# Adaptive-norm and top-2 expert layers: 256 dense tokens instead of 512, four sorted groups, tile results scattered as they come

### What does this kernel compute?

```python
# layer 0, after the pooling: every expert, gated by thresholded logits
h = gelu_tanh(einsum('bld,ehd->bleh', x, w1) + b1)
y = einsum('bleh,edh->blde', h, w2) + b2.T
x = x_in + einsum('blde,ble->bld', y, gates)
# layer 1: adapter and norm per batch row, then the top 2 of 8
x2 = norm(x + relu(x @ W1[lang] + b1[lang]) @ W2[lang] + b2[lang]) * gamma[lang] + beta[lang]
xn = norm(x2) * g + b
w, idx = top_k(softmax(xn @ gate_w), 2); w = w / w.sum()
cw = sum(w * one_hot(idx))
h = gelu(einsum('bld,edh->eblh', xn, w1) + b1)
out = einsum('ble,ebld->bld', cw, einsum('eblh,ehd->ebld', h, w2) + b2) + x2
return x + out
```

### What was edited?

- `GROUPS` holds three groups of 512 tokens and two of 256. The first four (1792 tokens, 14 blocks) are sorted, the last one (`OWN`) is dense. A layer-0 step of a 256-token group has two units, each of two chunks side by side in one bank, so layer 0 has 128 units as before.
- The tiles come in two parts. The tables of the first `TE` = 5 pair tiles are made after three groups, by the rows that are full by then; those of the other 9 pairs and 7 singles after the fourth group. Together there are 35 tile units.
- The fourth group's middle chain has places of its own (`FAST`), from unit 117.7 to the scatter at 131.2; the sixth tile's first unit is 138.
- The last stage is 8 experts on 256 tokens, 16 units, all with f16 splits; its weighted sum is kept in SBUF (`own_out`).
- A row of the sorted buffer carries its destination and its weight ahead of its values. A tile's output is multiplied by the weights and scattered by GpSimd to a buffer in token order (`give_back`), one indirect DMA for each 128 rows; 6 output buffers instead of 3. At the end plain DMAs load it (`load_back`), GpSimd adds the two shares of each token, and PE transposes them and adds the expert biases. The 24 indirect gathers, their weighting on DVE, the separate bias matmuls and the round trip of the weights through DRAM are gone.

```diff
-NG = 4
+GROUPS = [(0, 512), (512, 512), (1024, 512), (1536, 256), (1792, 256)]
+NG = len(GROUPS)
+OWN = NG - 1
...
-NP = GA * 512 * 2 // TS
+EARLY = 2
+TE = -(-(2 * GROUPS[EARLY + 1][0] - E * (TS - 1)) // TS)
 NS1 = E - 1
-PATTERN = "PPSPPSPPSPPSPPSPPSS"
+NP = (2 * TA - 2 * TE) // 2
+NTL = TE + NP + NS1
+PATTERN = "PSPSPPSPPSPSPSPS"
...
-NY = 3
+NY = 6
...
-PLACE = [LATE, MID, MID, {"s1": 5.5, "s2": 7.5, "lg": 17.6, "d": 17.2, "top": 17.8, "e": 19.0, "w": 21.5}]
+FAST = {
+    "h": -0.34, "act_h": -0.57, "xa": 1.03, "stats": 1.26, "rstd": 1.61, "s1": 2.07, "s2": 3.68, "stats2": 5.06, "rstd2": 5.52,
+    "n2": 7.13, "nT": 8.62, "xn": 8.05, "nb": 10.29, "hi": 9.89, "lo": 11.15, "lg": 10.12, "d": 10, "top": 10.23,
+    "rank": 11.73, "e": 11.04, "w": 12.02, "x2T": 5.75, "x2a": 6.09, "cT": 17.25, "scatter": 1.5,
+}
+PLACE = [LATE, MID, MID, FAST,
+         {"s1": 5.5, "s2": 7.5, "lg": 17.6, "d": 17.2, "top": 17.8, "e": 19.0, "w": 21.5, "split": 16.5}]
...
-SHARE, SHARE0, SHARE1 = 0.75, 1.0, 1.0
+SHARE, SHARE0, SHARE1 = 0.8, 1.0, 0.55
...
+            def sp_in(sp):
+                r = tile_number(sp, "sp", i)
+                if i == 0:
+                    sp.wait_ge(t_sc, 16 * 2 * TT[EARLY + 1])
...
+                if i == TE:
+                    sp.wait_ge(t_sc3, 16 * 2 * NTG[OWN - 1])
...
+            def give_back(z):
+                def fn(pool):
+                    pool.wait_ge(t_yo, i + 1)
+                    pool.indirect_dma_start(scy, bass.IndirectOffsetOnAxis(goal[:, i, z:z + 1], 0), yo[:, i % NY, z * D:z * D + D],
+                                            None).then_inc(t_ys[i % NY], 16)
+                return fn
...
+            done = tu[i] + nz - 1 + LAG + AT["yo"]
+            at("dve", done, dve_y)
+            for z in range(nz):
+                at("pool", done + 0.4 + 0.1 * z, give_back(z))
...
+        def load_back(g, k):
+            def fn(sp):
+                if g == 0 and k == 0:
+                    for y in range(NY):
+                        sp.wait_ge(t_ys[y], landed(y, range(NTL)))
+                    sp.wait_ge(s_m2, US)
+                row = k * TOK + GROUPS[g][0]
+                sp.dma_start(yg[:, k, TT[g]:TT[g] + NTG[g], :],
+                             scy[row:row + GROUPS[g][1], :].rearrange("(t p) d -> p t d", p=128)).then_inc(t_yg[g], 16)
+            return fn
+
+        def both(g):
             def fn(pool):
...
+                pool.wait_ge(t_yg[g], 32)
+                a = yg[:, 0, TT[g]:TT[g] + NTG[g], :]
+                pool.tensor_tensor(a, a, yg[:, 1, TT[g]:TT[g] + NTG[g], :], ALU.add).then_inc(t_mo, 1)
+            return fn
```

More of the change, by code:

```diff
@@ L23 @@
 EPS = 1e-5
-GA = 3
-TA = GA * 4
+TOK = GROUPS[OWN][0]
+TA = TOK // 128
+TT = [x // 128 for x, _ in GROUPS]
+NTG = [n // 128 for _, n in GROUPS]
 ZC = 7
 TS = 256
-NP = GA * 512 * 2 // TS
+EARLY = 2
+TE = -(-(2 * GROUPS[EARLY + 1][0] - E * (TS - 1)) // TS)
 NS1 = E - 1
-NTL = NP + NS1
-PATTERN = "PPSPPSPPSPPSPPSPPSS"
-SPARE = (NP - (NP * 2 - E) // 2) * TS + NS1 * 128
-NZ = -(-(E * GA * 512 + SPARE) // (128 * ZC))
-CAP = GA * 512
+NP = (2 * TA - 2 * TE) // 2
+NTL = TE + NP + NS1
+PATTERN = "PSPSPPSPPSPSPSPS"
+assert PATTERN.count("P") == NP and PATTERN.count("S") == NS1
+CAP = TOK
+NZ = -(-(E * CAP + TS) // (128 * ZC))
+ROW = 4 + 2 * D
 WS, XS, HS = 64.0, 16.0, 8.0
@@ L134, in step_order @@
     for p in range(2):
[L135 to L139, removed]
+        out += [(e, g) for g in range(3) for e in (2 * p, 2 * p + 1)]
+    out += [(e, g) for g in range(3) for e in range(4, 8)]
+    for g in (3, 4):
+        out += [(e, g) for e in range(4, 8)] + [(e, g) for e in range(4)]
     return out
@@ L145, with width, units_of, unit0 @@
 WARM = [52, 14, 10, 26]
-SHARE, SHARE0, SHARE1 = 0.75, 1.0, 1.0
+SHARE, SHARE0, SHARE1 = 0.8, 1.0, 0.55
 def build_adaln_ffn(nc, t, out):
     STEPS = step_order()
-    NS0 = 32
-    US = 4 * NS0
+    NS0 = len(STEPS)
+    def width(s):
+        return GROUPS[STEPS[s][1]][1]
+    def units_of(s):
+        return width(s) // 128
+    def unit0(s):
+        return sum(units_of(m) for m in range(s))
+    US = unit0(NS0)
     tu = [US + sum(TILES[m][0] for m in range(i)) for i in range(NTL)]
     UD = US + sum(x[0] for x in TILES)
-    UNITS = [("dense", s, c) for s in range(NS0) for c in range(4)]
+    UNITS = [("dense", s, c) for s in range(NS0) for c in range(units_of(s))]
     UNITS += [("tile", i, h) for i in range(NTL) for h in range(TILES[i][0])]
-    UNITS += [("dense", s, c) for s in range(NS0, NS0 + E) for c in range(4)]
-    SPL0 = [c for c in range(4) if c not in FULL[0]]
-    NF = len(FULL[0])
+    UNITS += [("own", e, h) for e in range(E) for h in range(2)]
+    SPL0 = [c for c in range(4) if c not in FULL]
+    NF = len(FULL)
     NU = len(UNITS)
-    def unit0(s):
-        return 4 * s if s < NS0 else UD + 4 * (s - NS0)
-    RES = [("dense", s) for s in range(NS0)] + [("tile", i) for i in range(NTL)] + [("dense", s) for s in range(NS0, NS0 + E)]
+    def chunks(u):
+        kind, v, c = UNITS[u]
+        if kind != "dense":
+            return list(range(4)) if kind == "tile" and TILES[v][0] == 1 else [2 * c, 2 * c + 1]
+        if units_of(v) == 4:
+            return [c]
+        return list(FULL) if c == 0 else SPL0
+    RES = [("dense", s) for s in range(NS0)] + [("tile", i) for i in range(NTL)] + [("own", e) for e in range(E)]
     res_of = {x: q for q, x in enumerate(RES)}
@@ L170, in last_unit @@
         kind, v = RES[q]
-        return unit0(v) + 3 if kind == "dense" else tu[v] + TILES[v][0] - 1
+        return unit0(v + 1) - 1 if kind == "dense" else tu[v] + TILES[v][0] - 1 if kind == "tile" else UD + 2 * v + 1
     with ExitStack() as ctx:
@@ L235, in build_adaln_ffn @@
         b1f = [sb(f"b1f{i}", [128, 4 * E]) for i in range(2)]
-        b2f = sb("b2f", [E, D])
-        b2T = [sb(f"b2T{i}", [D, E]) for i in range(2)]
+        b2f = sb("b2f", [128, D])
+        b2T = sb("b2T", [D, E])
         xh = sb("xh", [128, 2, N // 2], F16)
@@ L350, in build_adaln_ffn @@
         t_ys = [sem(f"t_ys{i}") for i in range(NY)]
-        t_yg = [sem(f"t_yg{i}") for i in range(TA)]
-        t_mo1 = sem("t_mo1")
+        t_yg = [sem(f"t_yg{g}") for g in range(OWN)]
+        t_cp = [sem(f"t_cp{g}") for g in range(OWN)]
+        t_wt = sem("t_wt")
+        t_id = sem("t_id")
+        t_tk = sem("t_tk")
+        t_sc3 = sem("t_sc3")
+        t_zi = sem("t_zi")
         t_mo = sem("t_mo")
@@ L449, in is_split @@
             kind, v, c = UNITS[u]
-            return kind == "tile" or c not in FULL[STEPS[v][0]]
+            return kind != "dense" or c not in (FULL if units_of(v) == 4 else (0,))
         SPLIT = [is_split(u) for u in range(NU)]
@@ L513, in group_of @@
         def group_of(kind, v):
[L514 to L519, removed]
+            return STEPS[v][1] if kind == "y" else v
+        done0 = {g: max(i for i, (_, k, v) in enumerate(terms) if k == "y" and group_of(k, v) == g) + 1
                  for g in range(NG)}
@@ L617, in fn @@
                     return
[L618 to L627, removed]
-                    pe.wait_ge(m_sp, 1)
-                    a, b_ = xbh[:, :], xbl[:, :]
-                    w_h = w16[:, e * 2048 + c * 128:e * 2048 + c * 128 + 128]
-                    w_l = w16[:, e * 2048 + 1024 + c * 128:e * 2048 + 1024 + c * 128 + 128]
+                if kind == "own":
+                    pe.wait_ge(m_sp, 1)
+                    bank_read(pe, u - 4)
+                    for k in range(2):
+                        off = v * 2048 + (2 * c + k) * 128
+                        w_h, w_l = w16[:, off:off + 128], w16[:, off + 1024:off + 1152]
+                        oo = o[:, k * TS:k * TS + TS]
+                        pe.matmul(oo, w_h, xbh[:, :], start=True, stop=False)
+                        pe.matmul(oo, w_h, xbl[:, :], start=False, stop=False)
+                        last = pe.matmul(oo, w_l, xbh[:, :], start=False, stop=True)
+                    last.then_inc(s_m1, 1)
+                    return
+                e, g = STEPS[v]
+                t0, n = GROUPS[g]
+                if c == 0:
+                    pe.wait_ge(s_w, e + 1)
+                    pe.wait_ge(p_x, batches_to(g))
+                t0 = t0 % (N // 2)
+                a = xh[:, GROUPS[g][0] // (N // 2), t0:t0 + n]
+                b_ = xl[:, GROUPS[g][0] // (N // 2), t0:t0 + n]
                 if u >= 4:
@@ L635, in fn @@
                     pe.wait_ge(p_ex, 2 * u + 2)
-                pe.matmul(o[:, :], w_h, a, start=True, stop=False)
-                pe.matmul(o[:, :], w_h, b_, start=False, stop=False)
-                pe.matmul(o[:, :], w_l, a, start=False, stop=True).then_inc(s_m1, 1)
+                for i, ch in enumerate(chunks(u)):
+                    w_h = wh[:, e, ch * 128:ch * 128 + 128]
+                    w_l = wl[:, e, ch * 128:ch * 128 + 128]
+                    oo = o[:, i * n:i * n + n]
+                    pe.matmul(oo, w_h, a, start=True, stop=False)
```

(200 more changed lines are left out.)

521 lines of the change are left out of this document (246 added, 275 removed), and 4 rows, old and new, of tables (LATE, MID).

### Where does the old version spend its time?

The page is one execution under the profiler, slowest core; times in us unless marked ns, Lnnn a source line. Parts: engine busy times, 40 slices in busy tenths (PEclk is TensorE's granted clock), DMA queues, the critical chain, the costliest instruction groups (busy, mean ns, idle before and its releaser), DMA issues.

```text
span 346.6 us, 6930 instructions
## 1 busy us (share of the span) xinstructions
PE 332.2 (96%) x2007; PEld 189.9 (55%) x2008; DVE 233.6 (67%) x720; ACT 231.6 (67%) x419; POOL 165.6 (48%) x167
## 2 busy tenths in 40 slices
PE   8798999999999999999999999998999999989994
PEld 6566664444444444545545545445798897434441
DVE  0335654877773777697888777844789896456774
ACT  1467467777777775678769766774677888656661
POOL 5399996600000575561885784760032430177720
PEclk9989999999999999999999999998999999999999
DMA  7749982260002955424444420121133411643321
GB/s 196 238 88 395 391 304 73 79 172 4 2 0 63 216 147 151 117 60 136 119 145 115 154 59 2 38 64 55 55 106 98 136 50 42 190 111 80 83 55 61
DMA packets 45582, 40.29 MB, mean 116 GB/s; under 512 B 6898, under 2 KB 39522, under 8 KB 45418
## 3 DMA queue, kind: packets, MB, share of 16 engines
q1 hardware_dynamic: 42952, 36.02, 35.6%
q0 software_dynamic: 1568, 3.18, 3.4%
q10 hardware_dynamic: 1026, 0.65, 0.6%
HBM read 27.72 MB, written 12.12 MB: 115 GB/s over the span
## 4 chain that ended last, share of the span: by engine, by line
PE 80%; issue 6%; POOL 5%; DVE 4%; ACT 2%; DMA 1%; DVEq 0%; ACTq 0%; POOLq 0%
PE bank L689 17%; PE bank L636 8%; PE bank L638 8%; PE bank L637 8%; PE bank L700 4%; PE bank L702 4%; PE bank L701 4%; POOL sorted_in L1815 2%; PE bank L613 2%; PE bank L1171 2%; PE bank L615 2%; POOL whl L1901 2%; PE bank L1115 2%; PE bank L614 2%; PE bank L677 2%
## 5 line engine op out<-in xcount | busy, mean ns | idle before, releaser
L724 ACT ACTIVATE bank<-bank,b1f 128x512 f32<-128x512 f32 x80 | 52.9, 661 | 54.0 <-PE bank L638 53.9
L748 DVE SCALAR_TENSOR_TENSOR l<-bank,h 128x512 f16<-128x512 f32 x111 | 75.4, 682 | 17.6 <-ACT h L736 15.4
L689 PE MATMUL bank<-h,w 128*128 128x512 f32 x160 | 82.6, 598 | 0.0
L817 POOL TENSOR_TENSOR acc<-acc,tmp 128x512 f32<-128x512 f32 x32 | 42.4, 1324 | 68.7 <-DVE tmp L795 58.7
L736 ACT ACTIVATE h<-bank 128x512 f16<-128x512 f32 x103 | 61.3, 595 | 3.4 <-PE bank L679 1.0
L724 ACT ACTIVATE h<-bank,b1f 128x512 f32<-128x512 f32 x80 | 55.0, 687 | 8.3 <-PE bank L638 7.4
L636 PE MATMUL bank<-xh,whl 128*128 128x512 f16 x128 | 48.5, 379 | 0.0
L638 PE MATMUL bank<-xh,whl 128*128 128x512 f16 x128 | 48.5, 379 | 0.0
L637 PE MATMUL bank<-xl,whl 128*128 128x512 f16 x128 | 48.5, 379 | 0.0
L718 ACT ACTIVATE bank<-bank,b1f 128x256 f32<-128x256 f32 (+1 forms) x76 | 27.2, 407 | 14.6 <-PE bank L615 14.0
L689 PEld LDWEIGHTS bank<-h,w 128*128 128x128 f32 x160 | 30.4, 192 | 11.2
(11 more groups left out here) (221 smaller groups left out, 642.9 us busy)
## 6 DMA issues: line engine op xcount, KB each, us to landing
Gs<-gates SPq DMA_DIRECT2D x40, 256.0 KB, 5.0
wraw<-in_w SPq DMA_DIRECT2D x16, 512.0 KB, 4.0
sorted_in<-zer SPq DMA_DIRECT2D x16, 448.0 KB, 6.0
wraw<-sorted_in SPq DMA_DIRECT2D x12, 128.0 KB, 2.2
sorted_in<-yo SPq DMA_DIRECT2D x12, 128.0 KB, 1.9
first<-in_xtm SPq DMA_DIRECT2D x1, 1024.0 KB, 8.8
mg<-in_gbc SPq DMA_DIRECT2D x8, 128.0 KB
w<-in_w SPq DMA_DIRECT2D x8, 128.0 KB, 2.4
```

The source lines that it names most:

```text
L689: pe.matmul(o[:, :], w2[:, e, j * 128:j * 128 + 128], h32[:, nfull[u] % NH, :], start=(c == 0), stop=(c == 3))\
L724: act.activation(o, bank[u % 4][:, :], ACT.Gelu if layer else ACT.Gelu_apprx_tanh, bias=b1f[layer][:, e * 4 + c:e * 4 + c + 1], scale=1.0 ...
L748: dve.scalar_tensor_tensor(l16[:, slot(u), :], bank[u % 4][:, :], HS, h16[:, slot(u), :], ALU.mult, ALU.subtract).then_inc(s_lo, 1)
L817: eng.tensor_tensor(a, a, tmp[:, i % NTMP, :], ALU.add).then_inc(s_acc, 1)
```

### What were the times without the change?

| | |
|---|---|
| median of 3 runs | 345.55 us (345.39 to 346.04) |
| the profiled execution, its own time | 348.43 us |
| its span in the profile | 346.6 us |
| PE busy | 332.2 us (96%) |
| VectorE (DVE) busy | 233.6 us (67%) |
| ScalarE (ACT) busy | 231.6 us (67%) |
| GpSimd (POOL) busy | 165.6 us (48%) |
| chain that ended last | PE 80%, issue 6%, POOL 5%, DVE 4% |

### What happened to the run time?

Slower: a run takes 1.1% more time than it did.

The kernel became 1.1% slower: 349.73 us median of 20 runs (346.84 to 351.45) against 345.78 us for 20 runs of the kernel before; ratio 1.0108, 95% interval 1.0089 to 1.0126. The forecast was 327 us, 319 to 336. The profiled execution took 351.45 us itself, its span is 349.6 us, 3.0 more than before.

A forecast was written before the change was run, and what follows sets the result against it. PE was taken to bound the kernel. Last stage minus 25.5, tiles plus 6.5, bias matmuls minus 3, middle chain minus 1 make minus 23; with 4.5 us against it, 345.6 - 23 + 4.5 gives about 327 us, range 319 to 336.

The forecast's parts named there:

- The last stage shrinks by 25.5 us: Last dense second-layer stage: 16 own units of 1.32 us, 21 us plus 5 of lag make 26, minus 25.5 us.
- the 3 us that the forecast had struck off for the old bias matmuls: Bias matmuls of 1.9 and 1.05 us leave the path for small accumulating ones, minus 3 us.
- Four more tile units cost 6.5 us: Tile stage: fourteen token tiles instead of twelve make 35 tile units, four more at about 1.6 us, plus 6.5 us.
- The dense first layer keeps its pace: Dense first layer, ahead of the tiles: the column count stays as it is, 128 units at the same pace.
- The fourth group's chain costs 2 us of stalls, the extra table and chain 2 more: GpSimd has 54 us of work in a stage of about 56: 2 us of stalls; early tile table and fifth chain, two more.
- Group four's chain ends before the sixth tile is due: Tile stage: group four's chain must end before the sixth tile; 2 us of stalls were expected there.
- The rival, write-backs that hold GpSimd for 2 us each, 350 us: Tile stage: 80 us of GpSimd work instead of 56, output buffers full, about 350 us; slower had chance 0.06.
- the forecast's terms for bias matmuls, chains, stalls and fills: Bias matmuls minus 3 us, last group's middle chain minus 1, stalls 2, extra table and chain two, start's memory fills half.

### Why was the prediction wrong?

The main cause of the measured outcome: the fourth group's middle chain and its share of the sort were put into a stretch (the last 16 units of layer 0 and the first ten of tiles) in which TensorE has to wait for them, and that stretch grew from 50.1 to 66.5 us. These 16.4 us, with 6.2 for the other tile units and 3.2 in the layer-0 units ahead of the stretch, ate the 23.0 us that the last stage gave. A kernel was run in which the tiles wait neither for the fourth nor for the third group's input scatters, and the third group's eight are spread between the chain's operations. It took 337.88 us instead of 349.73, and the stretch 54.5 us. It does the same work but leaves out the true layer-1 results of these two groups, so it prices the waits and is no version to use.

Point by point:

- **The last stage shrinks by 25.5 us.** The mechanism was right and the size near: it shrank by 23.0 us. The 16 units went at 1.3 us each, as forecast. The term left out was the end of the tokens: a transpose (0.11 us) and a bias matmul (0.22) for each of 16 token blocks, 5.3 us in all, where the stage had 12 transposes before, 1.3 us. The bias part of it, 3.5 us, is more than the 3 us that the forecast had struck off for the old bias matmuls.
- **Four more tile units cost 6.5 us.** Right: the tile units behind the first ten took 41.0 us for 25 where they had taken 34.8 for 21, at 1.64 and 1.66 us each.
- **The dense first layer keeps its pace.** Nearly: 16 units of 256-token steps took 29.8 us instead of 27.6. It isn't the matmuls: the f32 product of such a unit stands in four records where it had two, with 0.87 us of the chain against 0.86. TensorE waited twice in these units for the second part of a split, 1.5 us together, where it hadn't waited at all before; why VectorE was late there wasn't tested.
- **The fourth group's chain costs 2 us of stalls, the extra table and chain 2 more.** This is the step that failed. The forecast added up GpSimd's work, 54 us in a stage of 56 (its 35 write-backs at 1.0 us and 0.3 of issue are 45.5 us, not 44), and took a stage that can hold the work as one that can hold its order. GpSimd was idle 25.9 us ahead of the write-backs. What counted was one moment: the third group's eight scatters (1.27 us each with their issue, 222.2 to 232.1 us) stood in an in-order queue ahead of the two short operations that give the fourth group's rstd. VectorE waited 4.41 us, TensorE 3.7. Undoing this alone, with the scatters spread so that rstd comes between them, gave nothing (350.74 us): the first tile needs the last scatter to land, and units 124 to 128 grew by 5.2 us while 120 to 124 shrank by 4.7. Only where no tile waited for those scatters did the spread order gain, 5.1 us (337.88 against 342.95).
- **Group four's chain ends before the sixth tile is due.** It didn't: the table that this tile is addressed by was ready at 262.3 us, its data at 267.9, and TensorE was idle for 5.4 of the 10 us from 260. Its transposes stand in TensorE's queue ahead of matmuls of the tile before, so these waited too. VectorE's operations for the table also stood ahead of a split, for 2.2 us of waiting on TensorE. With the second table made early and the fourth group's rows written aside, so that no tile waits for that group, the kernel took 343.08 us, 6.7 less.
- **The rival, write-backs that hold GpSimd for 2 us each, 350 us.** The time came out near it, but by luck, as the reason didn't hold: the 35 write-backs took 0.97 us each, and GpSimd sat idle 25.9 us ahead of them. The page "DMA: Bandwidth & Descriptors" of the Trainium skill, section "Anatomy of one DMA — SWDGE (gpsimd) path", gives a DMA of this kind a fixed part of about 2.0 us plus bytes over 436 GB/s, an estimate of 2.15 us for the 64 KB of a write-back; the trace agrees, with 2.3 us at the median from issue to landing. That time runs beside GpSimd's next issue, which is why 0.97 us of the queue and 2.3 us of latency are two prices.
- **The clock**, which the forecast didn't name. TensorE's granted clock fell to 1.2 GHz once more than before, at about 263 us, after 3.8 us in which the engine was busy for 1.6, and stayed there until 273 us: the 256-column f16 matmuls of the sixth tile start 0.21 us apart there and 0.11 apart at full clock. "TensorE: Matmul & The Clock Gate" in the Trainium skill (section "Wait — 56ns, not 53.3ns?") has start-to-start as columns over 1.2 GHz, or columns over 2.4 GHz plus about 2.5 ns, an estimate of 0.213 and 0.109 us for 256 columns; the trace agrees. The low clock comes behind a wait and enlarges its cost. In the profiled execution of the 337.88 us kernel the clock stayed at 2.4 GHz; with the eight scatters in a row again it was 0.72 in the mean of 230 to 242 us.

What the traces and runs leave: of the 22.7 us between forecast and result, the waits for the fourth group's rstd, for the third group's scatters and for the sixth tile's table and data account for 11.9 (349.73 against 337.88). The trace of the 337.88 us kernel places the rest: the last stage gave 2.5 us less than forecast, the layer-0 units ahead of the stretch took 4.3 more than before where the forecast had nothing, and the stretch still took 54.5 us, 4.4 more than before, where the forecast's terms for bias matmuls, chains, stalls and fills come to 0.5. TensorE's largest waits there were 2.2 us for the bank that the first table held, 1.8 for tile inputs and 1.7 for the bank of the rank matmul, which VectorE had still to read. These were read, not tested by a run. Nor was any run made with the fourth group's chain left out altogether, so how much of the 4.4 us is that chain's own work stays open.

### To carry to other kernels

A queue that is half idle can still stand on the path: look for who must pass it in one moment, and whose turn comes behind whom. If two consumers need the same in-order engine at once, another order moves the wait and doesn't end it; take one consumer's dependence away first, and count an in-order TensorE as waiting for every transpose that was placed ahead of time. When work leaves a stage that hid other work, check that the chains which it hid are moved to a place with as much slack.

### Not expected of the hardware

- The start of the program takes a different time from trace to trace: the first gelu stood between 25.8 and 28.6 us in the traces of the changed kernel and its five variants, whose queues up to there are nearly the same. So two traces can be 3 us apart before the part that differs begins. One execution can mislead as well: with the scatters apart the profiled one took 348.87 us, where the median of four was 350.74.
- One trace of seven had TensorE's granted clock at the upper level in all slices of its page, and it was that of the fastest kernel, whose three other executions had means of 0.993 to 0.998. Each of the other traces had a stretch at 1.2 GHz between 224 and 280 us, the kernel before too, whose longest wait there was 0.8 us.
